# Completing h and shifting nu by DMA in a convolutional NNMF loop

## The diff under test

Both copies become DMAs that SyncE issues, four for each pair. Two move nu: 64 partitions by two groups, in runs of 1,740 bytes (one of them 1,736). Two complete h: 64 partitions by 15 rows, in runs of 120 bytes, 960 runs each; the first row of one group and the last of the other are spanned by one regular pattern, for which h gets one spare row of zeros. TensorE waits for one semaphore for each image and pair (doubled) and one for each buffer of nu (fanned) instead of h_ready and fan_ready. SyncE's loads of x and stores of the result move into the same loop of steps.

```diff
-HN = JB * ROW
+HN = (JB + 1) * ROW
...
+        def refills(m, b, k):
+
+            n = m // HALF * IMG + b
+            return b + 1 if n < IMG else IMG + (n - IMG) * PAIRS + k + 1
...
+                def fan(m, b, k):
+                    r = (b * PAIRS + k) % NUB
+                    sp.wait_ge(nu_ready, m * PAIRS + k + 1)
+                    sp.dma_start(nu[0:64, r, :, 1, :], nu[64:128, r, :, 0, :]).then_inc(fanned[r], 16)
+                    sp.dma_start(nu[64:128, r, :, 1, 0:NB - 1], nu[0:64, r, :, 0, 1:NB]).then_inc(fanned[r], 16)
+
+                def double(m, b, k):
+                    if final(m):
+                        if m + IMG < TURNS:
+                            sp.wait_ge(h_lower, refills(m + IMG, b, k))
+                            sp.sem_inc(doubled[b][k], 32)
+                        return
+                    sp.wait_ge(norm_ready, m * PAIRS + k + 1)
+                    every = h[:, b, pair(k)].rearrange("p g (j w) -> p (g j) w", w=ROW)
+                    every = every[:, 0:2 * JB + 1]
+                    sp.dma_start(every[0:64, 2::2], every[64:128, 1::2][:, 0:JB]).then_inc(doubled[b][k], 16)
+                    sp.dma_start(every[64:128, 0:2 * JB:2], every[0:64, 1::2][:, 0:JB]).then_inc(doubled[b][k], 16)
+
+                def step(m, b, k):
+                    turn(fan, m, b, 1, k)
+                    turn(double, m, b, -2, k)
+                    if k == PAIRS - 1:
+                        turn(store, m, b, -2)
+                        reload(m, b)
...
                 def recon(m, b, k):
                     u = m * PAIRS + k
                     wait(pe, nu_ready, u - 1)
-                    pe.wait_ge(h_ready, u + 1)
                     if isinstance(m, int) and m % HALF < IMG:
-                        n = m // HALF * IMG + b
-                        pe.wait_ge(h_upper, b + 1 if n < IMG else IMG + (n - IMG) * PAIRS + k + 1)
+                        pe.wait_ge(h_lower, refills(m, b, k))
+                        pe.wait_ge(h_upper, refills(m, b, k))
+                    else:
+                        pe.wait_ge(doubled[b][k], 8 * (m - b))
...
                 def update(m, b, k):
                     u = m * PAIRS + k
-                    pe.wait_ge(fan_ready, 2 * u + 2)
+                    pe.wait_ge(fanned[(b * PAIRS + k) % NUB], 24 * (m - b) + 32 * ((b * PAIRS + k) // NUB + 1))
...
-                def fan(m, b, k):
-
-                    act.wait_ge(nu_ready, m * PAIRS + k + 1)
-                    v = nu[:, (b * PAIRS + k) % NUB]
-                    nact(v[0:64, :, 1, :], v[64:128, :, 0, :], ACT.Copy).then_inc(fan_ready, 1)
-                    nact(v[64:128, :, 1, 0:NB - 1], v[0:64, :, 0, 1:NB], ACT.Copy).then_inc(fan_ready, 1)
-
...
                     V.tensor_tensor(own, own, windows(r), ALU.mult).then_inc(norm_ready, 1)
-
-                    dve.wait_ge(norm_ready, PAIRS * m + k + 1)
-                    every = windows(h[:, b, pair(k)])
-                    V.tensor_copy(every[0:64, :, 2::2, :], every[64:128, :, 1::2, :])
-                    V.tensor_copy(every[64:128, :, 0:JB - 1:2, :], every[0:64, :, 1::2, :]).then_inc(h_ready, 1)
```

More of the change, by code:

```diff
@@ L829, in nnmf @@
         hs_stored = sem("hs_stored")
[L830 to L833, removed]
+        zeros_set, h_upper, h_lower = sem("zeros_set"), sem("h_upper"), sem("h_lower")
+        doubled = [[sem(f"doubled{b}_{k}") for k in range(PAIRS)] for b in range(IMG)]
+        recon_full, recon_logged, y_ready, t_ready, nu0_ready, nu_ready = (
+            sem("recon_full"), sem("recon_logged"), sem("y_ready"), sem("t_ready"), sem("nu0_ready"), sem("nu_ready"))
+        fanned = [sem(f"fanned{i}") for i in range(NUB)]
         update_full, update_used, gs_step = sem("update_full"), sem("update_used"), sem("gs_step")
@@ L841, in rows @@
         def rows(b, g):
-            return windows(h[:, b, g, :])[:, :, 1::2, :]
+            return windows(h[:, b, g, :])[:, :, 1:JB:2, :]
         def fill_h(engine, b, g, upper):
@@ L889, in load, with reload, store @@
                                      xb_d[image].rearrange("(g c) p n -> p c g n", c=GC)[n]).then_inc(x_loaded[b], 16)
[L891 to L900, removed]
+                def reload(m, b):
+                    if final(m) and m + IMG < TURNS:
+                        sp.wait_ge(nu0_ready, PAIRS * m + PAIRS)
+                        load(b, m // HALF * IMG + b + IMG)
+                def store(m, b):
+                    if final(m):
                         sp.wait_ge(norm_ready, PAIRS * m + PAIRS)
@@ L903, in _ @@
                             q = a_block(*p)
-                            sp.dma_start(ha_d[half * IMG + b].rearrange("(g c) p n -> p c g n", c=GC)[n],
+                            sp.dma_start(ha_d[m // HALF * IMG + b].rearrange("(g c) p n -> p c g n", c=GC)[n],
                                          hs[q * GC:(q + 1) * GC, :, :]).then_inc(hs_stored, 16)
+                def fan(m, b, k):
[4 more added lines that the diff above has]
+                def double(m, b, k):
+                    if final(m):
+                        if m + IMG < TURNS:
[13 more added lines that the diff above has]
+                        reload(m, b)
+                for b in range(IMG):
+                    load(b, b)
+                for k in range(PAIRS):
+                    fan(0, 0, k)
+                slots(sp, step)
+                store(TURNS - 2, IMG - 2)
+                store(TURNS - 1, IMG - 1)
                 sp.wait_ge(hs_stored, LOADS * B)
@@ L934, in recon @@
                     wait(pe, nu_ready, u - 1)
-                    pe.wait_ge(h_ready, u + 1)
                     if isinstance(m, int) and m % HALF < IMG:
-                        n = m // HALF * IMG + b
-                        pe.wait_ge(h_upper, b + 1 if n < IMG else IMG + (n - IMG) * PAIRS + k + 1)
+                        pe.wait_ge(h_lower, refills(m, b, k))
+                        pe.wait_ge(h_upper, refills(m, b, k))
+                    else:
+                        pe.wait_ge(doubled[b][k], 8 * (m - b))
                     def moving(i, d):
                         at = (0, IB, IB - 1)[d]
-                        return h[:, b, 2 * k + i, :].rearrange("p (j w) -> p j w", w=ROW)[:, :, at:at + IB]
+                        return h[:, b, 2 * k + i, :].rearrange("p (j w) -> p j w", w=ROW)[:, 0:JB, at:at + IB]
                     conv(pr[(b * PAIRS + k) % 2][:, :, 0:NB].rearrange("p g (j i) -> p g j i", i=IB),
@@ L1008, in step @@
                     turn(recon, m, b, 1, k)
[L1009 to L1012, removed]
                     if k == 1:
@@ L1017, in _ @@
                     recon(0, 0, k)
-                    if k > 0:
-                        fan(0, 0, k - 1)
                 slots(act, step)
@@ L1054, in renew @@
                     if final(m) and m + IMG < TURNS:
-                        n = IMG + (m // HALF * IMG + b) * PAIRS + k + 1
+                        n = refills(m + IMG, b, k)
                         pool.wait_ge(norm_ready, m * PAIRS + k + 1)
@@ L1125, in normalise @@
                             dve.wait_ge(norm_ready, PAIRS * m + k + 1)
-                            fill_h(V, b, pair(k), False).then_inc(h_ready, 1)
+                            fill_h(V, b, pair(k), False).then_inc(h_lower, 1)
                         return
                     V.tensor_tensor(own, own, windows(r), ALU.mult).then_inc(norm_ready, 1)
-                    dve.wait_ge(norm_ready, PAIRS * m + k + 1)
-                    every = windows(h[:, b, pair(k)])
-                    V.tensor_copy(every[0:64, :, 2::2, :], every[64:128, :, 1::2, :])
-                    V.tensor_copy(every[64:128, :, 0:JB - 1:2, :], every[0:64, :, 1::2, :]).then_inc(h_ready, 1)
                 for i in range(2 * G):
@@ L1139, in _ @@
                 V.memset(h[0:64, :, :, 0:ROW], 0.0).then_inc(zeros_set, 1)
-                V.memset(h[64:128, :, :, HN - ROW:HN], 0.0).then_inc(zeros_set, 1)
-                dve.wait_ge(zeros_set, 2)
+                V.memset(h[0:64, :, :, JB * ROW:HN], 0.0).then_inc(zeros_set, 1)
+                V.memset(h[64:128, :, :, (JB - 1) * ROW:HN], 0.0).then_inc(zeros_set, 1)
+                dve.wait_ge(zeros_set, 3)
                 V.memset(h[:].rearrange("p b g (j i) -> p (b g j) i", i=IB)[:, :, IA:IB], 0.0).then_inc(zeros_set, 1)
                 for b in range(IMG):
-                    fill_h(V, b, slice(0, G), False).then_inc(h_ready, PAIRS)
+                    fill_h(V, b, slice(0, G), False).then_inc(h_lower, 1)
                 def step(m, b, k):
```

## What the kernel has to compute

```python
def nnmf_conv(x, w):
    wp = jnp.abs(w)
    wp = wp / jnp.maximum(wp.sum(axis=(1, 2, 3), keepdims=True), EPS)
    wt = transpose_kernel(wp, HEADS)
    x = x / jnp.maximum(x.sum(axis=1, keepdims=True), EPS)
    cout = wp.shape[0]
    h = jnp.full((x.shape[0], cout, x.shape[2], x.shape[3]), 1.0 / cout, x.dtype)

    def step(h, _):
        recon = conv2d(h, wt, HEADS)
        nu = x / jnp.maximum(recon, EPS)
        h = h * conv2d(nu, wp, HEADS)
        h = h / jnp.maximum(h.sum(axis=1, keepdims=True), EPS)
        return (h, None)
    h, _ = lax.scan(step, h, None, length=ITERS)
    return h
...
x_norm = layernorm_cf(x, g1, b1)
x = x + nnmf_conv(jnp.maximum(x_norm, EPS), Wc)
y = x.transpose(0, 2, 3, 1)
yn = layernorm_last(y, g2, b2)
hid = jax.nn.gelu(yn @ w_fc1 + b_fc1, approximate=False)
y = y + (hid @ w_fc2 + b_fc2)
return y.transpose(0, 3, 1, 2)
```

## Baseline

| what | value |
|---|---|
| median of 3 runs | 5472.7 us (5469.85 to 5478.53) |
| the profiled execution: time, span | 5473.8 us, 5472.0 us |
| PE, DVE, ACT, POOL busy | 90%, 88%, 75%, 51% |
| copies of h between rows, L1132 and L1133 (DVE) | 576 of 1123 ns and 576 of 885 ns |
| duplicates of nu, L999 and L1000 (ACT) | 600 of 928 ns each |
| x times y into nu, L1031 (POOL) | 600 of 2149 ns |
| mean granted TensorE clock | 0.971 |
| DMA over the span | 92.63 MB, mean 17 GB/s |

### Profiler output for the unedited kernel

How to read it: one execution, slowest core, us unless ns; L and a number is a source line. 1 busy time by engine, 2 the same in 40 slices (tenths; PEclk the granted TensorE clock), 3 DMA queues, 4 the chain that set the end, 5 groups by cost and what they waited for, 6 DMA issues and landing times. The chain is left out here.

```text
span 5472.0 us, 71005 instructions
## 1 busy us (share of the span) xinstructions
PE 4913.0 (90%) x23730; PEld 2303.4 (42%) x23730; DVE 4838.1 (88%) x5917; ACT 4105.5 (75%) x4972; POOL 2777.7 (51%) x1767
## 2 busy tenths in 40 slices
PE   5899998778999999999999899999999999998699
PEld 3444444334444444444444444444444444443244
DVE  5888888579999999999999899999999999998453
ACT  2666666667888888888888788888888888887465
POOL 0222222255666666666666666666666666665232
PEclk8999999889999999999999999999999999999799
DMA  2111110030000000000000400000000000000431
GB/s 56 37 37 36 41 40 28 19 50 0 0 0 0 0 0 0 0 0 0 0 0 0 68 10 0 0 0 0 0 0 0 0 0 0 0 0 16 104 82 54
DMA packets 37764, 92.63 MB, mean 17 GB/s; under 512 B 19744, under 2 KB 32320, under 8 KB 32320
## 3 DMA queue, kind: packets, MB, share of 16 engines
q1 hardware_dynamic: 35904, 72.49, 6.1%
q10 hardware_dynamic: 1792, 19.27, 1.3%
HBM read 50.79 MB, written 40.28 MB: 17 GB/s over the span
## 5 line engine op out<-in xcount | busy, mean ns | idle before, releaser
L1031 POOL TENSOR_TENSOR nu<-x,y 128x870 f32<-128x870 f32 x600 | 1289.4, 2149 | 1452.0 <-ACT y L987 1446.7
L923 PE MATMUL pu<-nu,mb 128*64 128x392 f32 x4800 | 963.2, 515 | 289.2 <-DVE h L1102 287.7
L923 PE MATMUL pr<-h,ma 128*64 128x435 f32 x4800 | 1005.9, 531 | 19.6 <-DVE nu L1095 10.2
L983 ACT ACTIVATE y<-pr,cst 128x870 f32<-128x870 f32 x600 | 591.4, 986 | 558.7 <-PE pr L928 558.6
L928 PE MATMUL pr<-h,ma 128*64 128x435 f32 x4800 | 1004.1, 530 | 0.0
L928 PE MATMUL pu<-nu,mb 128*64 128x392 f32 x4800 | 958.3, 512 | 0.0
L923 PEld LDWEIGHTS pu<-nu,mb 128*64 128x64 f32 x4800 | 384.3, 134 | 814.6 <-issue 768.1
L1095 DVE SCALAR_TENSOR_TENSOR nu<-pr,nu 128x870 f32<-128x870 f32 x600 | 639.6, 1066 | 37.6 <-POOL nu L1031 17.0
L1132 DVE COPY h<-h 64x840 f32<-64x840 f32 x576 | 646.7, 1123 | 19.7
L1102 DVE TENSOR_TENSOR h<-h,pu 128x392 f32<-128x392 f32 x1200 | 621.3, 559 | 32.7 <-PE pu L928 14.8
L1090 DVE SCALAR_TENSOR_TENSOR pr<-pr,y 128x870 f32<-128x870 f32 x600 | 639.4, 1066 | 7.1 <-ACT y L987 7.1
(11 more groups left out here) (164 smaller groups left out, 5715.9 us busy)
## 6 DMA issues: line engine op xcount, KB each, us to landing
xb_scratch<-xp SPq DMA_DIRECT2D x8, 1305.0 KB, 6.1
x<-xb_scratch SPq DMA_DIRECT2D x64, 163.1 KB, 8.3
ha_scratch<-hs SPq DMA_DIRECT2D x64, 157.5 KB, 3.5
ha<-ha_scratch SPq DMA_DIRECT2D x8, 1260.0 KB, 12.4
xin<-in_x ACTq DMA_DIRECT2D x8, 1176.0 KB, 7.3
x<-in_x SPq DMA_DIRECT2D x8, 1176.0 KB, 7.3
x_scratch<-x SPq DMA_DIRECT2D x8, 1176.0 KB, 5.6
x<-x_scratch SPq DMA_DIRECT2D x8, 1176.0 KB, 7.9
```

The costliest lines, as they stand in the source:

```text
L923: nc.tensor.matmul(banks[half, i], middle(i)[:, half], moving(i, 0), start=True, stop=True, skip_group_check=True)
L983: nact(guess, psum, ACT.Relu, bias=const(Wt, "neg_eps", 128)).then_inc(logged, 1)
L1031: P.tensor_tensor(nu[:, (b * PAIRS + k) % NUB, :, 0, :], x[:, b, pair(k)], y[:, (b * PAIRS + k) % 2], ALU.mult).then_inc(nu0_ready, 1)
```

## A guess before measuring

The prediction took TensorE's waits for VectorE as the bound: 19.53 against 17.93 us a turn, about 320 us over 200 turns. Taking 80 to 85%, a gain of about 260 us, it forecast 5,215 us, range 5,150 to 5,470 us.

## On the chip

Change in run time: -3.3%.

The changed kernel took 5,290.6 us (5,287.0 to 5,292.7, four runs) against 5,471.3 us for the kernel before in the same session. The ratio is 0.9667, with a 95% interval of 0.965 to 0.9683: faster by about 181 us, inside the stated range, with about 70% of the gain of about 260 us that was forecast.

What follows compares the result with a forecast made beforehand.

Steps and rivals of the forecast that it cites:

- What bound the loop: In the loop, TensorE waits for VectorE's multiply; taking both copies of h, about 2.0 us a pair, off VectorE nearly ends this.
- TensorE's own rate as the next limit: In the loop after the change, TensorE never waits: two pairs of 5.74 us and one of 6.45, 17.93 us a turn.
- The price of the DMAs: Per pair, 1,920 runs of 120 bytes and 256 of 1,740 cost 2.8 plus 2.4 us, 5.2 us, under TensorE's 5.98.
- The case that set the forecast's slow side: At 40 ns a short run, DMA takes 7.2 us a pair and bounds the loop; about 5,890 us; slower given 0.28.
- The results are needed about three pairs later, so a landing of some microseconds is hidden: In the loop, DMA results are read about three pairs after issue, so some microseconds of landing cost TensorE nothing.
- the 320 us: Over 200 turns, 19.53 us measured against 17.93 us without waits; 80 to 85% of it was expected as gain.
- ScalarE's part: In the loop, ScalarE loses two copies (those of nu) but was no limit; no size given.

## Afterwards

### Why the prediction was right in its direction and its range, and short by 76 us

**What bound the loop: right.** The forecast was that TensorE waited for VectorE, and that VectorE's two copies of h, about 2.0 us a pair, were what made it late. Before the change VectorE was busy 98.1 of 100 us in the loop (882.7 of 900). The main cause of the gain is that these copies left it: with the completion of h alone turned into DMAs the kernel took 5,185.5 us, 5.25% under the kernel before; with the duplicates of nu alone turned into DMAs it took 5,500.8 us, no gain at all. TensorE's wait for VectorE's multiply, 287.7 us over the loop before, fell to 20.9 us.

**TensorE's own rate as the next limit: right.** The forecast put a turn of a TensorE that never waits at 17.93 us against 19.53 us; 17.8 to 18.0 us was measured in 69 of 199 turns of the changed kernel, and in 191 of 199 once the DMAs of h went ahead of nu's and its normalisation was moved forward. One of the pairs that the forecast took at 5.74 us is 5.96 us by its own rows (7.34 us less a wait of 1.38 us); in a turn of the changed kernel without a wait the reconstructions start 5.7, 5.7 and 6.4 us apart, so the shorter figure was right.

**The price of the DMAs: the sum was met by errors that cancel, which is luck.** The forecast had 1,920 short runs a pair at 23 ns on one of 16 engines, 2.8 us. There are 3,712, nearly twice as many. With h's DMAs alone the engines were busy 48.2% of 800 us for 498,492 packets: 12.4 ns a packet (0.482 times 16 times 800 us over 498,492), 2.9 us a pair. The 23 ns came from packets of 340 bytes in the mean (0.41 MB over 1,211). With nu's DMAs alone the engines were busy 26.4% of 900 us for 137 pairs, 1.7 us a pair against 2.4 us forecast. Together that is 4.6 us; in the changed kernel it was 84.9% of 900 us for 147 pairs, 5.2 us, the number that was forecast. The case that set the forecast's slow side, 40 ns a run and a loop bound by DMA, did not come true.

The Trainium skill, page DMA: Bandwidth & Descriptors, section Why small descriptors are slow (HBM only), says that transfers from SBUF to SBUF do not suffer the penalty of small descriptors. The trace agrees only in part: a run of 120 bytes took 12.4 ns, which is 9.7 bytes per ns, while nu's long runs moved 16.0 bytes per ns of an engine (60.97 MB in 26.4% of 16 times 900 us). No run here moves such short runs to or from HBM.

**"The results are needed about three pairs later, so a landing of some microseconds is hidden": the step that failed.** It holds for nu: TensorE waited for nu's DMAs 6.3 us in all. It does not hold for h. Three pairs in the order of the program would be about 18 us (three of 5.98 us), but VectorE normalises a pair of h about one pair behind TensorE's schedule, and TensorE wants the result little more than one pair later, for the first pair of a turn 6.1 us. In the changed kernel the DMAs of h were issued behind the two of nu, and the rows came 6.9 us after the normalisation, 0.80 us too late. Such waits came 104 times and made 90.4 us. Either of two changes took them away. With h's DMAs and no DMAs of nu, and VectorE's order kept, the rows of such a pair were read 5.9 us after the normalisation without a wait, and TensorE's waits for h over the loop fell to 5.9 us too. With the normalisation and the DMAs of h moved ahead of those for nu, the same packets and bytes took 5,196.2 us, the waits for h fell to 8.2 us, and the gain was 277.6 us, 87% of the 320 us by which 200 turns exceed those of a TensorE that never waits. So most of the missing gain was lost because the rows of h had a short lead and nu's DMAs went in front of them, and not because the DMA engines could not carry the load. What SyncE's order would do without VectorE's was not tried.

**ScalarE's part: half right.** The forecast said that ScalarE was no limit. It did not draw the consequence that moving nu would then buy nothing and could only cost. It cost about 105 us: with nu back on ScalarE, which was then 89% busy, the kernel took 5,185.5 us instead of 5,290.6. With nu still moved by DMA, but h first, it took 5,196.2 us, so about 94 us of the 105 came from the order.

The loop does not account for everything. Between the halves, where x is loaded anew, one turn took 30.3 us and the three after the next one 22.7, 23.4 and 23.7 us in the changed kernel; before, the longest was 26.7 us, followed by 20.6, 21.3 and 21.6 us. These four turns are about 10 us longer than before, where others are shorter; no run isolates the cause.

### What to carry to other kernels

Give DMA first what the fullest engine copies. In this kernel the copies on ScalarE, an engine with room, cost at most about 7 us (5,185.5 us against 5,178.8 us for a kernel with neither these copies nor their DMAs), while their DMAs took a place in the queue ahead of the transfers that mattered. Work out, for each copy that becomes a DMA, the time from the instruction that makes the data to the matmul that reads it, and compare it with issue and landing together; a lead counted in steps of the program is not that time. Where the lead is short, produce and issue that transfer first in its step.

### What the runs showed of the hardware that was not expected

- Issuing a DMA occupied SyncE for longer when other DMAs had just been issued. With h's DMAs alone the first of a pair took 0.59 us to issue and the second 1.05 us (medians of 2000 to 2900 us); in the changed kernel, behind the two of nu, the second took 2.31 us in the median and up to 2.71 us. What is next in the program waits: a DMA of nu issued right after them took 2.26 us instead of 0.59 us. That SyncE is held until the queue has room is a reading of these times and not shown.
- What the same packets cost the engines depended on their order. The queue was busy 5.2 us a pair with nu's DMAs first and VectorE's normalisation late, and 4.6 us with both turned round (77.1% of 800 us for 135 pairs), which is no more than the two kinds cost in kernels of their own (2.9 and 1.7 us).
- VectorE's copies of h had not one duration but several: 0.59 us at the least, 1.37 us in the median for the first of them, 2.49 us at the most, and the long ones fell together with GpSimd's instructions (over 80% of the time of copies above 1 us, 6% of the time of the first copy when it took 0.6 us). The Trainium skill, page SBUF — State Buffer, section Terms, defines a shared port pair of VectorE and GpSimd, an exclusive lock that makes the loser wait. The trace agrees: with the copies gone, GpSimd's own product for nu went from 2.15 us to 2.04 us and its sum into gs from 1.22 us to 1.01 us; in the kernel with only nu's DMAs, where the copies stayed on VectorE, they were 2.16 us and 1.22 us.
